# A branch prefetch hint on the back edges of the attention loops of TensorE, VectorE and ScalarE

## The chip, the cores and the metric

The kernel runs on 1 core of one Trainium2 chip. Its time is the device time of one execution in microseconds (us), the median of several runs.

## The reference, cut to what matters

A transformer block on x of shape (2, 2048, 256): attention with 16 heads of 16 channels and rotary positions, beside a mixture of eight experts with the best two per token, both on the normalised input and both added to x.

```python
xn = _layernorm(x, axis=-1)
x = x + _L0_attn_ref(xn, w_qkv, w_out) + _L0_ffn_ref(xn, ...)
# attention, for each of the 2 x 16 heads:
scores = jnp.einsum('bhqd,bhkd->bhqk', q, k)
probs = jax.nn.softmax(scores, axis=-1)
out = jnp.einsum('bhqk,bhkd->bhqd', probs, v)
```

## The kernel before

Each engine has its own instruction stream, and semaphores order the streams. After the expert blocks comes attention, in 16 rounds called pairs: one pair is one head of both batch elements, with its 2048 queries in two halves. For each of the 16 key tiles of a half, TensorE makes four score products of 512 columns whose row maxima VectorE reduces (for the halves two ahead), the scores for ScalarE's exponential, and the eight products with the values; the banks for the maxima go round in a ring of three. Pair 0 and pair 15 are written out, and pairs 1 to 14 are a loop of seven rounds of two pairs on each of the three engines, every one with its own counter and its own closing branch. No barrier stands at that branch: the engines wait for each other only by the semaphores inside the pairs.

Of the kernel before, what the change touches and what calls it, by code (L numbers as in the profile page):

```python
# [51 lines left out]
NPAIR = NH  # L52
# [64 lines left out]
def program(nc, x, w_qkv, w_out, ln_g, ln_b, router_w, eg, eb, W1, b1, W2, b2, Wo, bo, table, out):  # L117
# [176 lines left out]
    def tiles(eng, count, body):  # L294

        body(0, 0)
        body(1, 1)
        with eng.Fori(1, count // 2) as i:
            for p in range(2):
                body(2 * i + p, p)  # L300
        if count % 2:
            body(count - 1, 0)

    def tile_of(k):


        return k // 8 % 2 * ST + k // ST * HT + k % 8
# [143 lines left out]
    def _(pool):  # L451
# [67 lines left out]
        def gather2(t0):  # L519
            for t in range(t0, t0 + NT // 2):  # L520
                gather(1, t, s_ga2)

        tiles(pool, NPAIR - 4, stage)
        pool.wait_ge(s_xm, 16 * (NT // 8))
        for p in range(2):
# [9 lines left out]
    def _(act):  # L535
# [27 lines left out]
        def copy_logits(t, p):  # L563
# [4 lines left out]
                           bank[p][:, 0:D].rearrange("p (h d) -> p h d", d=HD)).then_inc(s_vc, 1)  # L568

        tiles(act, NT, route_tile)  # L570
        copy_logits(NT - 1, 1)
        deviation(2)
# [34 lines left out]
        act.wait_ge(s_xtr, NT)  # L607
        act.wait_ge(s_vm, NT)
        tiles(act, NT, qk_tile)
        copy_turned_xn(NT - 1, 1)  # L610

# [48 lines left out]
        def pair(m, p, first=False, last=False):  # L660
            places = ring_places(first, last)
            for qh in range(2):
                n = 2 * m + qh
                for kt in range(ST):
                    probs(n, kt, 0)
                    probs(n, kt, 1)
                    if qh == 0 and kt % 2 and not last:
                        copy_turned(m + 1, 1 - p, kt // 2, places["T", 2, kt // 2][0])
                    if kt == 0 and not (first and qh == 0):
                        copy_out(n - 1)  # L670
# [4 lines left out]
        for p in range(2):  # L675
            act.wait_ge(s_ys[p], 16 * ((NBLK + 1 - p) // 2))
        pair(0, 0, first=True)
        with act.Fori(0, NPAIR // 2 - 1) as i:
            for p in range(2):
                pair(2 * i + 1 + p, 1 - p)  # L680
        pair(NPAIR - 1, 1, last=True)
# [4 lines left out]
    def _(pe):  # L686
# [295 lines left out]
        for s in range(2):  # L982
            scores(0, 0, 0, 0, s)
        pair(0, 0, first=True)
        with pe.Fori(0, NPAIR // 2 - 1) as i:
            for p in range(2):
                pair(2 * i + 1 + p, 1 - p)
        pair(NPAIR - 1, 1, last=True, beside=lambda kt: out_tile(kt - 2) if kt >= 2 else None)
# [10 lines left out]
    def _(dve):  # L999
# [284 lines left out]
        def pair(m, first=False, last=False):  # L1284
            places = ring_places(first, last)
            for qh in range(2):
                for kt in range(ST):
                    half, e0 = maxima_of(qh, kt)
                    more = half < 2 or not last
                    if kt == ST - LEAD and (qh == 0 or not last):  # L1290
                        minus_maxima(2 * m + qh + 1)
                    for e in range(e0, e0 + 4):
                        if e == e0 + 1 and kt == ST - LEAD + 1 and (qh == 0 or not last):
                            copy_rows(2 * m + qh + 1, places["R", qh + 1, 0][0])
                        if more:
                            max_read(2 * m + half, e, places["M", half, e][0])
                        if e == e0 + 1 and kt == 1 and not (first and qh == 0):
                            head_out(m, qh - 1, places["O", qh - 1, 0][0])
# [8 lines left out]
                copy_rows(0, places["R", 2, 0][0])  # L1307
            max_read(1, e, places["M", 3, e][0])
        pair(0, first=True)
        with dve.Fori(0, NPAIR // 2 - 1) as i:  # L1310
            for p in range(2):
                pair(2 * i + 1 + p)
        pair(NPAIR - 1, last=True)
# [71 lines left out]
```

## Time and profile before

| | before |
|---|---|
| median of 3 runs, us | 2646.78 (2644.13 to 2653.15) |
| the profiled execution's own time, us | 2639.02 |
| its span, us | 2637.2 |
| its mean granted TensorE clock | 0.965 |
| PE busy | 2503.0 us, 95% |
| VectorE (DVE) busy | 1958.8 us, 74% |
| ScalarE (ACT) busy | 1300.6 us, 49% |

A busy share is the time in which the engine had an instruction running. [...] "Idle before" an instruction is put down to what released it; "issue" is a wait for nothing that the profile shows. PE is TensorE's matmuls and PEld its weight loads.

### The profile page before, as it was taken

What the parts mean: (1) busy time and instruction counts of PE and PEld (TensorE: products, weight loads), DVE (VectorE), ACT (ScalarE), POOL (GpSimd) and SP (SyncE); (2) the same over time, 40 slices, a digit from 0 to 9 for tenths busy, and PEclk for the clock granted to TensorE, in tenths of its full rate; (3) what the DMA queues carried; (4) which work ended last, traced back from release to release, by engine and by line L of the source; (5) the groups of instructions that cost most, each with busy time, mean ns of one, the idle gap of its engine ahead of it and who ended that gap; (6) DMA issues with size and microseconds to landing.
All of it is one profiled execution on the core that took longest, in us unless ns stands there. A gap on an engine that the chain in (4) does not pass through costs nothing.

```text
span 2637.2 us, 44576 instructions
## 1 busy us (share of the span) xinstructions
PE 2503.0 (95%) x13494; PEld 1448.3 (55%) x13494; DVE 1958.8 (74%) x3866; ACT 1300.6 (49%) x1627; POOL 279.1 (11%) x364
## 2 busy tenths in 40 slices
PE   5769999999999999999999999999999999999999
PEld 4437888888888887434334334333433433433435
DVE  6764555555555555898888888888889889889874
ACT  3621111111111111277766767767767767767774
POOL 0270000000000001001001001000100104413400
PEclk9889999999999999599999999999989999999999
DMA  7036444544455451000000000000100002201201
GB/s 254 34 124 215 170 171 172 181 169 167 170 182 181 167 172 43 1 1 2 2 3 1 2 3 1 2 2 1 49 19 1 2 2 34 33 8 28 33 1 65
DMA packets 125352, 189.16 MB, mean 72 GB/s; under 512 B 18368, under 2 KB 101216, under 8 KB 125024
## 3 DMA queue, kind: packets, MB, share of 16 engines
q1 hardware_dynamic: 112864, 169.89, 18.7%
q0 software_dynamic: 12288, 16.82, 3.2%
q8 instruction: 99, 1.62, 0.3%
q14 instruction: 101, 0.83, 0.1%
HBM read 153.05 MB, written 33.10 MB: 71 GB/s over the span
## 4 chain that ended last, share of the span: by engine, by line
PE 81%; DVE 11%; issue 3%; POOL 3%; ACT 1%; SPq 1%; DMA 1%; ACTq 0%; DVEq 0%; POOLq 0%
PE bank L862 20%; PE bank L888 19%; PE sc L793 15%; PE bank L804 10%; DVE r L1250 10%; PE bank L793 5%; PE sc L873 4%; PE bank L846 3%; POOL slot_rows L459 1%; PE sc L738 1%; POOL slot_rows L465 1%; PE bank L856 1%; PE sc L778 1%; PE sc L940 1%; PE bank L733 0%
## 5 line engine op out<-in xcount | busy, mean ns | idle before, releaser
L1250 DVE TENSOR_REDUCE r<-bank 128x1 f32<-128x512 f32 x2048 | 1286.3, 683 | 189.1 <-PE bank L862 188.6
L658 ACT ACTIVATE r<-sc 128x1024 f32<-128x1024 f32 x1024 | 992.8, 1022 | 309.1 <-PE sc L873 306.3
L862 PE MATMUL bank<-turned 48*128 48x512 f32 x2048 | 799.0, 488 | 46.8 <-issue 15.8
L862 PEld LDWEIGHTS bank<-turned 48*128 48x128 f32 x2048 | 329.5, 190 | 719.0 <-DVE r L1250 599.4
L888 PE MATMUL bank<-r 128*17 128x512 f32 x4096 | 549.8, 609 | 0.1
L873 PE MATMUL sc<-turned 50*128 50x512 f32 x2048 | 494.1, 423 | 2.0 <-ACT r L658 2.0
L630 ACT ACTIVATE r<-r 128x512 f32<-128x512 f32 x156 | 98.4, 631 | 674.0 <-DVE r L1187 674.0
L793 PE MATMUL sc<-r 128*128 128x256 f32 x1872 | 425.3, 380 | 2.2 <-ACT r L619 2.2
L793 PEld LDWEIGHTS sc<-r 128*128 128x128 f32 x1872 | 356.9, 191 | 51.6 <-ACT r L619 2.9
L804 PE MATMUL bank<-r 128*128 128x256 f32 x1248 | 275.8, 379 | 2.2 <-DVE r L1201 2.2
L873 PEld LDWEIGHTS sc<-turned 50*128 50x128 f32 x2048 | 244.5, 189 | 37.2 <-ACT r L658 24.8
L804 PEld LDWEIGHTS bank<-r 128*128 128x128 f32 x1248 | 234.2, 190 | 32.9 <-DVE r L1201 2.6
L1214 DVE TENSOR_TENSOR r<-bank,r 128x256 f32<-128x256 f32 x78 | 29.5, 419 | 215.7 <-PE bank L804 215.7
L498 POOL CAST r<-qk 128x256 fp32r (+1 forms) x64 | 26.7, 417 | 1238.2 <-PE bank L846 1236.4
L793 PE MATMUL bank<-r 128*128 128x256 f32 x624 | 147.4, 379 | 0.0
L646 ACT CAST turned<-bank 128x512 fp32r<-128x512 f32 x128 | 75.0, 587 | 140.0 <-PE bank L846 140.0
L888 PEld LDWEIGHTS bank<-r 128*17 128x17 f32 x4096 | 68.2, 95 | 136.8 <-issue 131.7
L1197 DVE SCALAR_TENSOR_TENSOR r<-sc,r 128x256 f32<-128x256 f32 x312 | 135.5, 476 | 0.0
L793 PEld LDWEIGHTS bank<-r 128*128 128x128 f32 x624 | 118.6, 190 | 16.1
L1183 DVE TENSOR_SCALAR r<-bank,r 128x256 f32<-128x256 f32 x156 | 68.3, 479 | 68.4 <-PE bank L793 68.4
L1183 DVE TENSOR_SCALAR r<-sc,r 128x256 f32<-128x256 f32 x156 | 68.2, 478 | 63.3 <-PE sc L793 61.5
L511 POOL DMA_INDIRECT qk<-slot_out,pos x64 | 98.8, 1544 | 18.9 <-issue 18.4
(145 smaller groups left out, 1268.0 us busy)
## 6 DMA issues: line engine op xcount, KB each, us to landing
r<-in_L_ffn_W_dram SPq DMA_DIRECT2D x78, 1024.0 KB, 6.5
r<-in_L_ffn_Wo_dram SPq DMA_DIRECT2D x39, 1024.0 KB, 5.4
slot_rows<-qk SPq DMA_DIRECT2D x13, 771.0 KB, 15.5
r<-slot_rows SPq DMA_DIRECT2D x39, 256.0 KB, 5.3
slot_out<-r SPq DMA_DIRECT2D x39, 256.0 KB, 2.2
r<-in_L_attn_x_dram SPq DMA_DIRECT2D x4, 1024.0 KB, 11.0
qk<-in_L_attn_x_dram SPq DMA_DIRECT2D x4, 1024.0 KB, 9.5
out_dram<-qk SPq DMA_DIRECT2D x16, 256.0 KB, 2.1
```

Of the source, the lines that this page charges most:

```text
L511: pool.indirect_dma_start(moe[:, t, :], None, slot_out, bass.IndirectOffsetOnAxis(ap=pos[:, choice, t:t + 1], axis=0), compute_op=ALU.add) ...
L630: nc.scalar.activation(sil[u % 2], x2c[u % 2], ACT.Silu).then_inc(s_sl, 1)
L658: nc.scalar.activation(pexp[kt % 2][s], sc[s], ACT.Exp).then_inc(s_exp, 1)
L793: ins = mm(bk[:, i * BLK:(i + 1) * BLK], w_up[p][:, j * DC + c, h0:h0 + P], hT[p][:, c, :], start=(c == 0), stop=(c == DC - 1))
L804: ins = mm(bank[5 + p][:, a * D:(a + 1) * D], hid[p][:, c, a * P:(a + 1) * P], w_dn[p][:, c, :], start=(c == 0), stop=(c == HC - 1))
L846: ins = tp(dst[:, i * P:(i + 1) * P], stg[j // 2 % 2][:, j % 2 * 4 + i, :], ident)
L862: mm(dst, qT[p][r * HR:r * HR + SROWS, q0:q0 + P], kT[p][r * HR:r * HR + SROWS, k * 512:(k + 1) * 512], start=True, stop=True).then_inc(s_ ...
L873: ins = mm(sc[s][:, r * 512:(r + 1) * 512], kT[p][r * HR:r * HR + ROWS, kt * P:(kt + 1) * P], qT[p][r * HR:r * HR + ROWS, q0:q0 + 512], st ...
L888: ins = mm(bank[6][j * 32:j * 32 + VW, :], vbuf[p][r][:, kt, :], pexp[kt % 2][s][:, r * 512:(r + 1) * 512], start=(kt == 0), stop=(kt == S ...
L1183: ins = V.tensor_scalar(x2c[u % 2][:, i, :], bank[3 + u % 2][:, i * BLK:(i + 1) * BLK], eprm[p][:, HC + 2 * u + i:HC + 2 * u + i + 1], CLI ...
L1197: ins = V.scalar_tensor_tensor(hid[p][:, 2 * u + i, :], bank[1 + u % 2][:, i * BLK:(i + 1) * BLK], eprm[p][:, 2 * u + i:2 * u + i + 1], si ...
L1250: V.tensor_reduce(mx[:, r, t, k:k + 1], bank[held], AX_X, ALU.max).then_inc(s_mr, 1)
```

## The change

Each of the three attention loops is built with `hint_back_edge=True`. [...] The loops over expert blocks stay as they are.

```diff
+    def rounds(engine):
+        return nc.Fori(0, NPAIR // 2 - 1, engines=[engine], hint_back_edge=True)
+
 ...
-        with act.Fori(0, NPAIR // 2 - 1) as i:
+        with rounds(mybir.EngineType.Activation) as i:
 ...
-        with pe.Fori(0, NPAIR // 2 - 1) as i:
+        with rounds(mybir.EngineType.PE) as i:
 ...
-        with dve.Fori(0, NPAIR // 2 - 1) as i:
+        with rounds(mybir.EngineType.DVE) as i:
```

## Rows read from the trace of the kernel before

**Rows 1.** Waits, 940 to 2560 us: who waited for whom, total, times, longest.
```profile
PE bank L862 <- issue: 15.8, 6, 2.7
```

**Rows 2.** Timeline about 1762 us: start, duration, engine, operation, idle before it.
```profile
1762.04 0.59 ACT L652 COPY r<-bank 128x512 f32<-128x512 f32 x1
...
1764.38 0.90 PE L862 MATMUL bank<-turned 48*128 48x512 f32 x2 [2.65 <-issue]
...
1765.21 2.48 DVE L1250 TENSOR_REDUCE r<-bank 128x1 f32<-128x512 f32 x4 [3.22 <-PE bank L862]
```

**Rows 3.** Windows: length, busy of PE, PEld, DVE, ACT, POOL; granted clock, DMA.
```profile
1290.00:1390.00 100.00, 95.60 (x568) 38.45 (x569) 85.19 (x148) 69.04 (x76) 6.62 (x14) 0.96 0.01 2
...
1490.00:1590.00 100.00, 95.39 (x561) 38.27 (x557) 83.34 (x143) 67.88 (x75) 6.61 (x14) 0.95 0.01 2
...
1760.00:1780.00 20.00, 17.21 (x82) 7.49 (x85) 11.77 (x22) 9.79 (x12) 0.74 (x2) 0.74 0.01 4
...
1950.00:2050.00 100.00, 95.44 (x558) 39.06 (x554) 82.92 (x143) 67.44 (x75) 6.61 (x14) 0.93 0.01 2
```

## The prediction

> In the attention loop TensorE sets the pace: away from the back edges it is busy 98% of the time. The loop has seven rounds and so six taken back edges, and the trace has exactly six idle stretches of TensorE before the round's first maximum product that no other engine ended, 15.8 us in all, 2.6 us each [rows 1]. I read them as the time to fetch the loop's head after the taken branch. VectorE waits through the same stretch for TensorE's product [rows 2], so whatever its own branch and ScalarE's cost lies hidden behind TensorE's.
>
> A second cost follows each gap. [...] In the stretches that hold a back edge the missing clock is 0.04 of 100 us, 0.05 of 100, 0.26 of 20 and 0.07 of 100, thus 4, 5, 5.2 and 7 us of full-speed work [rows 3]. That is about 5 us an edge, 30 us for six.
>
> [...]
## The result, and the profile after

| | before | after |
|---|---|---|
| median of 6 runs, us | 2645.65 (2643.89 to 2653.15) | 2603.37 (2601.48 to 2607.33) |
| ratio, 95% interval | | 0.9845 (0.9826 to 0.9864) |
| span of the profiled execution, us | 2637.2 | 2601.2 |
| mean granted clock of TensorE, as a share of full speed | 0.965 | 0.976 |
| PE matmul busy, us | 2503.0 | 2482.6 |

The kernel is 42 us faster in the median and 36 us in the profiled pair. The trace of the kernel after names 21 instructions BRANCH_PREFETCH_HINT, one at the head of each of the seven rounds on each of the three engines, 31 to 61 ns each and 0.8 us together. The six gaps of [rows 1] have no line any more. These are TensorE's own waits in the kernel after, 1150 to 2560 us (total, times, longest), the whole list:

```profile
PE bank L867 <- DVE r L1255: 7.7, 19, 0.5
PE sc L878 <- ACT r L663: 1.8, 6, 0.5
PE bank L861 <- DVE r L1255: 0.4, 1, 0.4
```

The timeline of the kernel after at the back edge that answers to [rows 2]. The copy of L657 (L652 before) is ScalarE's, and the two matmuls of L867 at 1749.30 are the first of the round. They follow the eight of L893 at once, and the granted clock stays at 1.00.

```profile
1748.32 1.05 PE L893 MATMUL bank<-r 128*17 128x512 f32 x8
1749.30 0.18 PEld L867 LDWEIGHTS bank<-turned 48*128 48x128 f32 x1 [0.85 <-DVE r L1255]
1749.30 0.88 PE L867 MATMUL bank<-turned 48*128 48x512 f32 x2
1749.51 0.59 ACT L657 COPY r<-bank 128x512 f32<-128x512 f32 x1
...
1749.84 2.48 DVE L1255 TENSOR_REDUCE r<-bank 128x1 f32<-128x512 f32 x4 [0.21 <-PE bank L867]
```

The windows of the kernel after, columns as in [rows 3]: the granted clock is 1.00 in each, where the three long ones before had 0.93 to 0.96.

```profile
1300.00:1400.00 100.00, 97.94 (x601) 39.46 (x599) 89.52 (x154) 73.71 (x81) 6.59 (x14) 1.00 0.01 2
1500.00:1600.00 100.00, 98.03 (x603) 39.39 (x600) 89.91 (x156) 73.53 (x82) 8.06 (x17) 1.00 0.01 2
1700.00:1800.00 100.00, 98.03 (x602) 39.38 (x599) 89.60 (x154) 74.06 (x82) 8.05 (x17) 1.00 0.01 2
1900.00:2000.00 100.00, 98.02 (x601) 39.60 (x602) 89.76 (x154) 73.11 (x80) 6.58 (x14) 1.00 0.01 2
```

How much of it lies in the loop is read from a mark that comes once in each half of a pair, VectorE's reciprocal. The one in pair 0 and the one just after the loop, first in the kernel before:

```profile
1153.31 0.25 DVE L1274 RECIPROCAL r<-bank 128x16 f32<-128x16 f32 x1
...
2531.54 0.26 DVE L1274 RECIPROCAL r<-bank 128x16 f32<-128x16 f32 x1 [0.15 <-PE bank L856]
```

and in the kernel after:

```profile
1154.22 0.25 DVE L1279 RECIPROCAL r<-bank 128x16 f32<-128x16 f32 x1
...
2494.36 0.26 DVE L1279 RECIPROCAL r<-bank 128x16 f32<-128x16 f32 x1 [0.15 <-PE bank L861]
```

1378.2 us became 1340.1, so the loop gives 38.1 us. The rest of the program is 2 us longer in this pair of executions: 0.9 ahead of the loop, and 1.2 behind it (106.8 from the mark to the end, where it was 105.7). The last experiment comes back to the 1.2.

The page's lines of the instruction queues (packets, MB, share) changed too. In the kernel before:

```profile
q8 instruction: 99, 1.62, 0.3%
q14 instruction: 101, 0.83, 0.1%
```

and after:

```profile
q8 instruction: 94, 1.54, 0.3%
q14 instruction: 54, 0.44, 0.1%
```

Both moved fewer packets than before, 94 for 99 and 54 for 101. The experiments show which queue belongs to which engine.

### The profile page after: what moved, and what is told of

It is laid out like the page before. It is cut to its first block, busy times and chain, and to the rows that moved or that the text cites. A ratio compares the mean times of both kernels' runs of the same rounds, so it can differ in the third digit from the quotient of the medians.

```text
span 2601.2 us, 44597 instructions
## 1 busy us (share of the span) xinstructions
PE 2482.6 (95%) x13494; PEld 1440.4 (55%) x13494; DVE 1958.4 (75%) x3866; ACT 1300.7 (50%) x1627; POOL 277.6 (11%) x364
## 4 chain that ended last, share of the span: by engine, by line
PE 81%; DVE 11%; POOL 3%; issue 3%; ACT 1%; SPq 1%; DMA 1%; DVEq 0%; ACTq 0%; POOLq 0%
PE bank L867 20%; PE bank L893 18%; PE sc L798 16%; PE bank L809 10%; DVE r L1255 10%; PE bank L798 5%; PE sc L878 4%; PE bank L851 3%; POOL slot_rows L470 1%; PE sc L743 1%; POOL slot_rows L464 1%; PE bank L861 1%; PE sc L783 1%; PE sc L945 1%; PE bank L738 0%
## 5 line engine op out<-in xcount | busy, mean ns | idle before, releaser
L867 PE MATMUL bank<-turned 48*128 48x512 f32 x2048 | 791.4, 483 | 31.2 <-DVE r L1255 9.1
L867 PEld LDWEIGHTS bank<-turned 48*128 48x128 f32 x2048 | 325.6, 188 | 695.7 <-DVE r L1255 599.7
L893 PE MATMUL bank<-r 128*17 128x512 f32 x4096 | 540.8, 600 | 0.1
L878 PE MATMUL sc<-turned 50*128 50x512 f32 x2048 | 488.5, 419 | 3.0 <-ACT r L663 3.0
L878 PEld LDWEIGHTS sc<-turned 50*128 50x128 f32 x2048 | 239.1, 186 | 37.3 <-ACT r L663 26.0
L893 PEld LDWEIGHTS bank<-r 128*17 128x17 f32 x4096 | 68.0, 95 | 133.9 <-issue 128.9
```

What stands on the lines that cost most here:

```text
L867: mm(dst, qT[p][r * HR:r * HR + SROWS, q0:q0 + P], kT[p][r * HR:r * HR + SROWS, k * 512:(k + 1) * 512], start=True, stop=True).then_inc(s_ ...
L878: ins = mm(sc[s][:, r * 512:(r + 1) * 512], kT[p][r * HR:r * HR + ROWS, kt * P:(kt + 1) * P], qT[p][r * HR:r * HR + ROWS, q0:q0 + 512], st ...
L893: ins = mm(bank[6][j * 32:j * 32 + VW, :], vbuf[p][r][:, kt, :], pexp[kt % 2][s][:, r * 512:(r + 1) * 512], start=(kt == 0), stop=(kt == S ...
```

## The experiments

Theory A of the expectations: TensorE's late fetch of the loop's head is the whole cost, and the hint on its loop is enough. Rival B: the hint does nothing, and the gain comes from the code moving by one place. Rival C: each engine fetches late at its own branch, and before the change the three pauses overlapped. Rival D: the clock falls belong to the branch, not to the gap.

Every ratio is to the kernel before as it ran beside the experiment: 2641.92 us in the median of 25 runs for the first four, 2640.02 us in 10 runs for the last two.

### The hint on TensorE's loop alone

```diff
-        return nc.Fori(0, NPAIR // 2 - 1, engines=[engine], hint_back_edge=True)
+        return nc.Fori(..., hint_back_edge=engine == mybir.EngineType.PE)
```

> The hint stands on TensorE's loop alone; the loops of VectorE and ScalarE close without it. Theory A (TensorE's late fetch of the loop's head is the whole cost, the others' lies inside it with room to spare): the same as with all three hints, 2600 to 2608 us, no idle stretch of TensorE over 1 us at a back edge, granted clock 1.00 through the loop. Rival C (each engine fetches late at its own branch, and they only overlap): VectorE now pauses 2 to 3 us at each of its six back edges, the three banks of maxima stay full and TensorE waits for VectorE instead of for nothing that shows; 2630 to 2646 us if the clock falls again, about 2618 us if it doesn't.

Measured: 2635.43 us, ratio 0.9976 (0.9961 to 0.9991), so 6.5 us are gained of some 40. Theory A falls, C stands. The timeline of this kernel at a back edge:

```profile
1768.65 0.88 PE L867 MATMUL bank<-turned 48*128 48x512 f32 x2
...
1769.46 0.39 PE L867 MATMUL bank<-turned 48*128 48x512 f32 x1
1769.61 0.48 PE L878 MATMUL sc<-turned 50*128 50x512 f32 x2
1769.80 1.94 ACT L663 ACTIVATE r<-sc 128x1024 f32<-128x1024 f32 x2 [0.20 <-PE sc L878]
1770.86 2.48 DVE L1255 TENSOR_REDUCE r<-bank 128x1 f32<-128x512 f32 x4 [1.88 <-PE bank L867]
1771.60 0.28 PEld L867 LDWEIGHTS bank<-turned 48*128 48x128 f32 x1 [1.95 <-DVE r L1255]
1771.60 0.79 PE L867 MATMUL bank<-turned 48*128 48x512 f32 x1 [1.52 <-DVE r L1255]
```

TensorE runs over its branch without a pause and fills the three banks. VectorE then stands idle for 1.88 us. The label names TensorE's product, but the round's first product had begun at 1768.65, 2.2 us ahead of the reduction that reads it, where in the kernel after 0.54 us lie between the two (1749.30 and 1749.84): the engine named had long been done. At four of the six back edges the same pause is put down to nothing at all, as at the sixth:

```profile
2344.35 2.48 DVE L1255 TENSOR_REDUCE r<-bank 128x1 f32<-128x512 f32 x4 [1.89 <-issue]
```

TensorE finds no free bank and waits, 1.5 us here, and in the windows of this kernel the clock falls for 10 us right behind it:

```profile
1769.00:1772.00 3.00, 1.48 (x8) 0.91 (x7) 1.14 (x2) 2.54 (x4) 0.00 (x0) 0.89 0.01 5
1772.00:1782.00 10.00, 10.00 (x39) 3.94 (x39) 4.90 (x11) 2.52 (x3) 0.00 (x0) 0.52 0.00 1
1782.00:1792.00 10.00, 9.84 (x62) 4.21 (x58) 8.67 (x14) 7.26 (x9) 1.48 (x3) 1.00 0.00 0
```

### The hint on the loops of VectorE and ScalarE

```diff
-        return nc.Fori(0, NPAIR // 2 - 1, engines=[engine], hint_back_edge=True)
+        return nc.Fori(..., hint_back_edge=engine != mybir.EngineType.PE)
```

> The hint stands on the loops of VectorE and ScalarE; TensorE's closes without it. Theories A and C both: TensorE keeps its six gaps of 2.6 us and the clock falls behind them, 2642 to 2650 us. If it comes in below 2630 us, the pause was not TensorE's own fetch. The trace should show the instruction queue's packets for the two hinted engines gone and TensorE's left.

Measured: 2644.94 us, ratio 1.0018 (1.0002 to 1.0033). TensorE's six gaps are back in its waits:

```profile
PE bank L867 <- issue: 14.3, 6, 2.5
```

The instruction queues of this kernel:

```profile
q8 instruction: 99, 1.62, 0.3%
q14 instruction: 54, 0.44, 0.1%
```

Only q14 fell. With TensorE's hint alone only q8 had: 94 packets, and q14 still 101. So q8 is TensorE's queue and q14 carries the other two engines'. With this the gaps of the kernel before can be looked up: at each of the six, q8 moved one packet between 0.7 us ahead of the gap's start and 0.3 us behind it. In the kernel after, the 6 us ahead of the back edge at 1749.30 hold no packet of q8. So this packet belongs to the gap, and is gone with it.

### A plain instruction in the hint's place

```diff
         with rounds(...) as i:        # hint_back_edge=False in all three
+            act.sem_inc(s_mark, 1)    # ScalarE's loop
 ...
+            pe.sem_inc(s_mark, 1)     # TensorE's loop, and the same two in VectorE's
+            pe.sem_inc(s_mark, 1)
```

> No hint anywhere. In the hint's place each round of each of the three loops has one plain instruction more (an increment of a semaphore that nobody waits for), so that every body is exactly as long as with the hint and all that follows its first instruction is moved by the same one place. Theory A (the hint's prefetch does it): as before the change, 2642 to 2650 us, six gaps. Rival B (the gain is that of moving the code by one place against the blocks in which it is fetched): 2600 to 2608 us, no gaps.

The trace has 44,597 instructions, as many as the kernel after; before it were 44,576, so 21 are added, one to each round on each engine, although two increments are written for TensorE and VectorE.

Measured: 2644.16 us, ratio 1.0001 (0.998 to 1.0023), and TensorE's gaps unchanged:

```profile
PE bank L869 <- issue: 15.6, 6, 2.7
```

Rival B falls. It is the hint that brings the gain, not the place of the code.

### A gap in the middle of the round, all hints on

```diff
         with rounds(mybir.EngineType.Activation) as i:
             for p in range(2):
+                if p == 1:
+                    for k in range(4):
+                        nc.scalar.copy(cst[:, C_COS:C_SIN], cst[:, C_SIN:C_REV]).then_inc(s_dly, 1)
+                        act.wait_ge(s_dly, 4 * i + k + 1)
                 pair(2 * i + 1 + p, 1 - p)
```

> All three hints stay. At the start of the second pair of each round, halfway between two back edges, ScalarE makes four extra copies of 128x512, one behind the other, some 3 us in all, of a table that nobody reads any more; TensorE must wait for the exponentials behind them. If the clock fall is the price of any gap of some 2.5 us in TensorE's work: seven falls to the lower level and 2603 + 7 x (2.5 + 4.3) = 2650 us. If the fall belongs to the branch and its fetch and not to the gap: the granted clock stays at 1.00 through the loop and the time is 2603 + 7 x 2.5 = 2620 us.

Measured: 2611.54 us, ratio 0.9898 (0.9878 to 0.9917). Both numbers expected were off, since ScalarE's slack took most of the delay. In the middle of a round the timeline shows these two waits of TensorE:

```profile
1473.10 0.51 PE L883 MATMUL sc<-turned 50*128 50x512 f32 x2 [0.28 <-ACT r L664]
...
1474.02 0.50 PE L883 MATMUL sc<-turned 50*128 50x512 f32 x2 [0.19 <-ACT r L664]
```

The granted clock stayed at 1.00 through the loop, but gaps so short don't show whether a gap or only a branch brings the fall.

### The same with seven copies

```diff
-                    for k in range(4):
+                    for k in range(7):
 ...
-                        act.wait_ge(s_dly, 4 * i + k + 1)
+                        act.wait_ge(s_dly, 7 * i + k + 1)
```

> All three hints stay, and ScalarE makes seven extra copies of 128x512 at the start of the second pair of each round, where the run before had four. Four copies took 2.57 us and cost 1.1 us a round in two short gaps of TensorE, 0.3 us the longest, with no clock fall. Each further copy should lengthen the gap by its 0.68 us: some 2.3 us in one piece, 3.1 us a round in all. Theory A' (a gap of over some 2 us brings the fall, whatever made it): the clock falls to the lower level behind most of the seven gaps, and the time is 2603 + 7 x (3.1 + 4) = about 2653 us. Rival D (only the branch and its fetch bring it): granted clock 1.00 through the loop, 2603 + 7 x 3.1 = about 2625 us.

Measured: 2668.70 us, ratio 1.0093 (1.0065 to 1.0122); the profiled execution, with 2679.51 us, is the longest of the seven. TensorE now waits 2.2 us in one piece (timeline of this kernel, in the middle of a round):

```profile
1481.56 1.94 ACT L664 ACTIVATE r<-sc 128x1024 f32<-128x1024 f32 x2 [0.20 <-ACT cst L688]
1482.64 0.29 PEld L883 LDWEIGHTS sc<-turned 50*128 50x128 f32 x2 [2.53 <-ACT r L664]
1482.64 0.80 PE L883 MATMUL sc<-turned 50*128 50x512 f32 x2 [2.22 <-ACT r L664]
```

Its windows show what the clock does then. Some falls last longer than any at the back edges of the kernel before:

```profile
1480.00:1490.00 10.00, 7.78 (x26) 3.25 (x25) 4.05 (x6) 6.14 (x9) 0.00 (x0) 0.60 0.00 0
1491.00:1521.00 30.00, 29.84 (x136) 11.41 (x132) 18.42 (x30) 16.70 (x19) 3.64 (x8) 0.64 0.00 1
1523.00:1553.00 30.00, 29.62 (x182) 11.93 (x180) 26.82 (x48) 22.34 (x26) 2.96 (x6) 1.00 0.01 2
```

Rival D falls: no branch is near, every loop is hinted, and yet the clock falls to 0.50 behind each of the seven gaps. From four copies to seven the time rose by 57 us. Three more copies of 0.69 us account for 7 x 2.1 = 14 us of it at most; the other 43 us go with the clock.

### The hint on TensorE and VectorE, not on ScalarE

```diff
-        return nc.Fori(0, NPAIR // 2 - 1, engines=[engine], hint_back_edge=True)
+        return nc.Fori(..., hint_back_edge=engine != mybir.EngineType.Activation)
```

> The hint stands on the loops of TensorE and VectorE; ScalarE's closes without it. With TensorE's hint alone VectorE stood idle 1.9 us at an edge, TensorE waited 1.5 us for it, and 30 us of the gain were lost. If VectorE's fetch was all of that and ScalarE's fits into its slack of some 0.4 to 0.8 us a key tile: 2602 to 2607 us, granted clock 1.00 through the loop, no wait of TensorE for ScalarE's exponentials over 0.3 us at the edges. If every engine's late fetch costs as much, TensorE waits for ScalarE 1 to 2 us an edge: 2612 us without clock falls, 2630 to 2640 us with them.

Measured: 2603.84 us, ratio 0.9857 (0.9818 to 0.9897): all of the gain, without ScalarE's hint. TensorE's waits for ScalarE in the loop are no longer than with it:

```profile
PE sc L878 <- ACT r L663: 0.9, 4, 0.4
```

This kernel's q14 has 90 packets where the kernel after has 54. So ScalarE's hint accounts for 36 of the 47 packets saved there, and they are worth nothing in time.

Behind the loop ScalarE's hint even costs a little. In the last pair of the kernel after, ScalarE starts one exponential late:

```profile
2540.57 3.77 ACT L663 ACTIVATE r<-sc 128x1024 f32<-128x1024 f32 x4 [2.39 <-PE bank L893]
```

The label names a product that had ended 0.7 us earlier. The same exponential in the kernel without ScalarE's hint:

```profile
2537.51 1.94 ACT L663 ACTIVATE r<-sc 128x1024 f32<-128x1024 f32 x2 [0.55 <-PE sc L878]
```

In the kernel after, q14 moved one packet in that pause, from 2539.0 to 2539.5 us; without ScalarE's hint it moved none in the 3 us before the exponential. The four kernels with ScalarE's hint all have such a pause behind the loop, the four without it none. With four extra copies in ScalarE's loop it comes four exponentials earlier, with seven copies one copy and six exponentials earlier, so it belongs to a place in ScalarE's instructions, as a late fetch would. From the mark behind the loop to the end the kernels without ScalarE's hint take 105.6 to 105.7 us and those with it 106.7 to 108.4, the kernel after 106.8.

## Why the prediction was right in its size and wrong in two steps

The change puts a prefetch hint at the head of each round of the three attention loops. The kernel went from 2645.65 to 2603.37 us, ratio 0.9845 (0.9826 to 0.9864).

**The main cause.** Before the change TensorE stood still for 2.6 us at each of six back edges (15.8 us), its instruction queue moved one packet about the start of each of these gaps, and its granted clock fell to 0.50 right behind them, mostly for some 10 us. With the hints neither is left, and the loop takes 1340.1 us where it took 1378.2. An ordinary instruction in the hint's place gave 2644.16 us and the same six gaps, so it is the hint and not the position of the code. VectorE had a pause of its own at the back edge, 1.9 us with the hint on TensorE's loop alone, and the gain came only with the hint on both. The author reads each pause as a late fetch of the loop's first instructions. TensorE's 2.6 us without a wait that shows and the packet of instructions at each gap's start, both gone with the hint, support that; what the packets held no trace shows.

**The step on TensorE's gaps held.** The prediction read six unexplained gaps of 2.6 us as six back edges and expected all 15.8 us to go. They went. That it is a fetch rests on the one packet at each of the six gaps (q8, between 0.7 us ahead of its start and 0.3 us behind it), gone with the hint; how the hint acts no run shows.

**The step on the clock held in kind, and its size was somewhat high.** The prediction took the falls for a consequence of the gaps, 5 us an edge. With all hints on and a gap of 2.2 us put into the middle of each round, far from any branch, the granted clock fell to 0.50 behind all seven gaps and the kernel took 2668.7 us; with gaps of 0.3 us in the same place it never fell in the loop, and the kernel took 2611.5 us. In the loops of all these kernels every fall stood right behind a gap of TensorE of 1.5 to 2.7 us. The size: the loop gained 38.1 us, 15.8 of it gaps, so the falls cost 22 us and not 30, or 3.7 an edge. The missing clock was read about right: in steps of 1 us the six falls hold 28.9 us of it. Its price was too high, because the prediction counted each missing hundredth of the clock as lost work, which no run shows. These are the kernel before right behind its third gap and after that (length, busy time of PE, PEld, DVE, ACT and POOL with their instructions, then the granted clock):

```profile
1764.00:1775.00 11.00, 10.62 (x40) 4.77 (x40) 5.90 (x11) 4.46 (x5) 0.00 (x0) 0.53 0.01 4
1775.00:1785.00 10.00, 9.84 (x65) 4.45 (x63) 8.23 (x13) 6.68 (x8) 1.48 (x3) 1.00 0.00 0
```

At 0.53 TensorE makes 40 matmuls in 10.6 busy us; at 1.00 the kernel after makes 601 in 100 us. So here about half the clock left nearly two thirds of the pace and not half of it. Probably this is because VectorE, 90% busy at a granted clock of 1.00, limits the loop nearly as much as TensorE; that reason is argued, not shown.

**The step on the last round failed: it named the wrong engine, and 8 us for about 1.** The prediction gave 8 us back for a wrong hint at the loop's exit, as a gap of TensorE of 2.6 us and a clock fall of 5. No run shows that the hint is wrong where the branch is not taken, and TensorE had neither gap nor fall there: from the last half inside the loop to the first one behind it, VectorE's reciprocals are 44.6 us apart in both kernels. What came late was ScalarE's code in the last pair. ScalarE stood idle there for 2.4 us while one packet of instructions came in, TensorE waited 1.8 us in all for its exponentials in that pair where it had waited 0.9, and the granted clock stayed at 1.00. From behind the loop to the end the profiled execution took 106.8 us with ScalarE's hint and 105.7 without it, the other two hints being there in both. How the hint makes that fetch late is not shown.

The sum was right by luck: the clock term was 8 us too high and the term of the last round 7 too high with the other sign, so -46 + 8 came out at the 38 us measured in the loop.

**The step on the other engines was right of the kernel before and would have misled about the change.** The prediction called whatever VectorE's and ScalarE's branches cost hidden behind TensorE's gap. Hidden it was, by running at the same time, not by being small. With the hint on TensorE alone the kernel took 2635.4 us, against 2641.9 for the kernel before in the same series: VectorE stood idle 1.9 to 2.2 us at the back edges, the three banks of maxima stayed full, TensorE waited some 1.6 us for one, and at five of the six edges the clock fell again. A pause of VectorE, somewhat shorter than TensorE's, thus kept all but 6.5 us of the gain. With the hint on VectorE and ScalarE alone the kernel took 2644.9 us and gained nothing. TensorE's hint is worth little without VectorE's, and the others' are worth nothing without TensorE's. What ScalarE's branch costs in the loop did lie in its slack: with TensorE and VectorE hinted and ScalarE not, 2603.8 us, though q14 moved 36 packets more.

**What stays open.** The medians of the first comparison differ by 42 us, the loop gave 38.1 in the profiled executions, and their spans differ by 36. The kernel before scatters: its medians were 2645.65 us in the first 6 runs, 2641.92 in 25 later ones and 2640.02 in 10 others, and its runs beside the experiments lay between 2633 and 2652 us. Against these medians the kernel after gains 37 to 42 us. The lengths of the falls may be what varies: at the back edges of the traces with gaps they lasted from 3.4 to 31 us. No run shows the clock of the median execution.

## What to carry to other kernels

When TensorE has a few equal idle stretches that nothing released, count them against the taken branches of its loop, and price each with the clock fall behind it: here the fall cost 3.7 us an edge and the gap 2.6. Before removing such a stretch on one engine, ask what every engine that it must hand buffers to does in the same microseconds. A pause hidden by another pause can come to light when the first is gone, as VectorE's 1.9 us did here, so put the hint on the loops of all engines that would otherwise hold up the slowest one. Leave it off where it saves nothing: ScalarE's did not shorten the kernel (2603.4 us with it, 2603.8 without), and behind the loop it cost about 1 us.

## What the runs showed of the hardware

- The granted clock did not fall behind TensorE's waits of up to 0.9 us in the attention of the kernel after. Of two gaps of 1.2 us one had a fall behind it, of six of some 1.6 us five had, and all six of 2.6 us and all seven of 2.2 us had one. A single short gap cost far more than itself: with one of 2.2 us and a fall of 31 us the two halves of its pair took 15 us longer, and with a fall of 10 us they took 7.4 us longer. In a fall the granted clock was 0.50.
- At the granted clock of 0.53 TensorE kept nearly two thirds of its pace (40 matmuls in 10.6 us, against 601 in 100 us at 1.00).
- At the loop's exit, where the branch is not taken, the hints of TensorE and VectorE showed no cost (44.6 us between VectorE's reciprocals across the exit, with the hints and without). With ScalarE's hint one pause of ScalarE of 1.8 to 2.4 us stood behind the loop in three kernels, and one of 1.1 us in the fourth; it made the kernel after about 1 us longer.
- The hints lowered the number of instruction packets: TensorE's queue 99 to 94, the queue of VectorE and ScalarE 101 to 54, 36 of those 47 by ScalarE's hint.
